# Key product of the rotary embedding on GpSimd: two operations of 512 columns instead of one of 1024

### What is the reference?

```python
xn = _layernorm(x)
q, k, v = heads(xn @ wq), heads(xn @ wk), heads(xn @ wv)    # k and v repeated 4 times
logits = heads(xn @ wr)                                     # 4 per head
tk_vals, tk_idx = top_k(logits, 2); tk_w = softmax(tk_vals)
member = one_hot(tk_idx, 4).sum(-2) > 0
pos = cumsum(member, axis=2) - member
for n in range(4):
    c, s = cos_c[pos[..., n]], sin_c[pos[..., n]]
    qr = q * c + _rotate_half(q) * s
    kr = k * c + _rotate_half(k) * s
    scores = where(causal & member[..., n][:, :, None, :], qr @ kr.T * SCALE, NEG)
    outs.append(softmax(scores) @ v)
y = (tk_w[..., None] * take_along_axis(stack(outs, 3), tk_idx[..., None], 3)).sum(3)
return x + y @ wo + ffn(xn)
```

### What was edited?

`multiply_k` computed the products with cosines (c = 0) and with sines (c = 1) in one operation. Now a loop issues one operation for each, 512 columns wide, one directly behind the other, and the second one carries the signal.

```diff
-                tt(prod_k[:, :, :].rearrange("p c (s i) -> p c s i", s=2),
-                   k_sb[:, kv % 2].rearrange("p c (o i) -> p c o i", o=1).broadcast_to([128, 2, 2, N]),
-                   pair_cs[:, hp % 2].rearrange("p c (s i) -> p c s i", s=2), ALU.mult).then_inc(k_prod, 1)
+                for c in range(2):
+                    last = tt(prod_k[:, c].rearrange("p (s i) -> p s i", s=2),
+                              k_sb[:, kv % 2, c].rearrange("p (o i) -> p o i", o=1).broadcast_to([128, 2, N]),
+                              pair_cs[:, hp % 2, c].rearrange("p (s i) -> p s i", s=2), ALU.mult)
+                last.then_inc(k_prod, 1)
```

### Where does the old version spend its time?

The page is one execution under the profiler, slowest core; times in us unless marked ns, Lnnn a source line. Parts: engine busy times, 40 slices in busy tenths (PEclk is TensorE's granted clock), DMA queues, the critical chain, the costliest instruction groups (busy, mean ns, idle before and its releaser), DMA issues.

```text
span 3028.3 us, 62745 instructions
## 1 busy us (share of the span) xinstructions
PE 2613.7 (86%) x13410; PEld 2040.0 (67%) x13410; DVE 2430.5 (80%) x6211; ACT 2256.4 (75%) x7011; POOL 2152.3 (71%) x2827
## 2 busy tenths in 40 slices
PE   2888888888898889888898988888988898888998
PEld 1666676666776667766676766667766677666776
DVE  4788788887877888788887888878878887888876
ACT  2677777777787778777777877778777777777886
POOL 2777777777776767677776777677777777677785
PEclk9999999999999999999999999999999999999999
DMA  3444443444443444434444444444344444444442
GB/s 102 103 105 107 93 101 93 107 94 106 102 95 90 107 103 97 104 91 106 94 106 97 98 98 103 105 94 106 90 104 103 97 107 94 100 99 100 105 105 62
DMA packets 160875, 300.49 MB, mean 99 GB/s; under 512 B 29649, under 2 KB 55761, under 8 KB 160433
## 3 DMA queue, kind: packets, MB, share of 16 engines
q1 hardware_dynamic: 160432, 295.74, 41.7%
HBM read 14.61 MB, written 4.19 MB: 6 GB/s over the span
## 4 chain that ended last, share of the span: by engine, by line
DVE 31%; PE 26%; ACT 22%; issue 18%; DVEq 2%; ACTq 1%; DMA 0%; SPq 0%; POOL 0%; POOLq 0%
PE p_far L425 9%; DVE neg_max L863 6%; PE p_near L435 5%; DVE prod_q L838 4%; PE p_misc L465 3%; DVE ssum L807 2%; PE p_pt L443 2%; DVE smax L803 2%; ACT cs L605 2%; DVE probs L892 2%; ACT hT L611 2%; ACT p_exp L639 2%; ACT probsT L646 2%; ACT p_exp L637 2%; ACT cs L604 2%
## 5 line engine op out<-in xcount | busy, mean ns | idle before, releaser
L425 PE MATMUL p_far<-qk 128*128 128x256 f32 x4096 | 1072.2, 402 | 126.5 <-DVE merged L849 102.1
L425 PEld LDWEIGHTS p_far<-qk 128*128 128x128 f32 x4096 | 777.3, 199 | 288.6 <-DVE merged L849 149.2
L1041 POOL TENSOR_SCALAR_AFFINE_SELECT merged<-merged 128x256 f32<-128x256 f32 x1024 | 415.8, 413 | 743.2 <-DVE merged L849 495.5
L1022 POOL TENSOR_TENSOR prod_k<-k_sb,pair_cs 128x1024 f32<-128x1024 f32 x256 | 604.8, 2362 | 88.5 <-issue 50.7
L863 DVE TENSOR_REDUCE neg_max<-merged 128x2 f32<-128x512 f32 (+1 forms) x1024 | 526.3, 545 | 69.4 <-issue 39.9
L435 PE MATMUL p_near<-qk 128*128 128x256 f32 x2048 | 553.1, 395 | 0.1
L849 DVE TENSOR_TENSOR merged<-p_far,later 128x512 f32<-128x512 f32 x512 | 349.9, 683 | 216.6 <-ACT later L618 156.1
L1051 POOL TENSOR_SCALAR scaled<-exp,recip,wslot 128x128 f32<-128x128 f32 (+1 forms) x1024 | 507.7, 506 | 1.8 <-DVE recip L871 1.2
L618 ACT ACTIVATE later<-p_far 128x512 f32<-128x512 f32 x512 | 303.5, 593 | 175.4 <-PE p_far L425 174.8
L435 PEld LDWEIGHTS p_near<-qk 128*128 128x128 f32 x2048 | 371.5, 202 | 32.2 <-DVE merged L856 0.5
L637 ACT ACTIVATE p_exp<-merged,neg_max 128x128 f32<-128x128 f32 x512 | 189.7, 370 | 271.6 <-DVE probs L892 270.1
(11 more groups left out here) (135 smaller groups left out, 4517.3 us busy)
## 6 DMA issues: line engine op xcount, KB each, us to landing
pair_cs<-cs SPq DMA_DIRECT2D x1024, 128.0 KB, 3.3
qk<-rot SPq DMA_DIRECT2D x512, 256.0 KB
qk<-code SPq DMA_DIRECT2D x512, 16.0 KB
x_ln<-in_L_attn_x_dram SPq DMA_DIRECT2D x32, 128.0 KB, 3.9
x_out<-in_L_attn_x_dram SPq DMA_DIRECT2D x32, 128.0 KB, 2.1
out_dram<-x_out SPq DMA_DIRECT2D x32, 128.0 KB, 3.4
wq_sb<-in_L_attn_wq_dram SPq DMA_DIRECT2D x1, 512.0 KB, 7.9
wo_sb<-in_L_attn_wo_dram SPq DMA_DIRECT2D x1, 512.0 KB, 5.6
```

The source lines that it names most:

```text
L425: last = mm(bank[:, 256 * s:256 * s + 256], q[:, 256 * s + 128:256 * s + 256], key[:, slot_t, :], start=True, stop=True)
L1022: tt(prod_k[:, :, :].rearrange("p c (s i) -> p c s i", s=2), k_sb[:, kv % 2].rearrange("p c (o i) -> p c o i", o=1).broadcast_to([128, 2, ...
L1041: nc.gpsimd.affine_select(out=at, in_=at, pattern=[[0, 2], [-1, 128]], compare_op=ALU.is_ge, fill=low_fill, base=0, channel_multiplier=1). ...
```

### How long did it take before?

| what | value |
|---|---|
| median time (3 runs: 3028.49 to 3030.63) | 3030.1 us |
| time of the profiled execution | 3030.11 us |
| span of the profiled execution | 3028.3 us |
| TensorE busy | 2613.7 us (86%) |
| VectorE (DVE) busy | 2430.5 us (80%) |
| ScalarE (ACT) busy | 2256.4 us (75%) |
| GpSimd (POOL) busy | 2152.3 us (71%) |
| chain that ended last, largest shares | DVE 31%, PE 26%, ACT 22%, issue 18%, POOL 0% |

### What was predicted before the run?

VectorE, TensorE and ScalarE were taken to set the end between them. Of 47 us added to GpSimd, a quarter, 12 us, might reach VectorE, 5 to 8 us after slack: 3035 us, between 3008 and 3050.

### Did it help?

The kernel now needs 0.58% more time.

The changed kernel takes 3049.68 us (median of 5 runs, 3044.9 to 3050.86), beside 3030.63 us for the kernel before in the same comparison. The ratio is 1.0058, with a 95% interval of 1.0044 to 1.0072: slower by some 18 us.

A forecast was written before the change was run, and what follows sets the result against it.

The forecast's parts named there:

- GpSimd time: Key product on GpSimd: two operations of 512 columns instead of one of 1024, some 0.19 us more, 256 times.
- stalls on the memory: Small VectorE operations stand still while GpSimd works on operands in the same memory; 6 us at most, inside the total.
- strongest rival: VectorE gets in between the halves: second xn ends about 1.2 us earlier, about 3005 us; faster by over 0.2%: 0.27.
- Two products cost about 2548 ns, 47 us in all.: On GpSimd, two products of 512 columns replace one of 2362 ns; 256 of them add 47 us.
- A quarter of GpSimd's extra time gets through, by the scaling; 5 to 8 us.: Delay passes mask waits to the scaling VectorE waits on: 12 us on VectorE, 5 to 8 us after other slack.
- xn, VectorE's normalized input, is not let in between the two halves of the product, and ends later.: On VectorE beside GpSimd's product, xn ends 0.19 us later, 32 times: 6 us at most.
- The two rotations: Back-to-back GpSimd operations; a VectorE sum of 32 columns took 2.40 us, ending with the second, not let in between.

### Why the forecast had the right side and the wrong cause

**The outcome and its main cause.** The kernel became slower by a ratio of 1.0058, about 18 us, and some 16 us of it come from where GpSimd's loop now lies in its code, above all where it begins, and not from the longer product. Splitting the product put ten more instructions ahead of the loop. After each of the 13 jumps back GpSimd then waited for instructions 2.0 us longer (77.3 us in all instead of 50.7 us), with one more instruction transfer per jump (318 instead of 305). With ten idle increments put ahead of the loop and the product left whole, the kernel took 3046.45 us beside 3032.12 us, the same ratio of 1.0058, though its wait at the head is longer still (93.8 us in all), so that the equal ratio is in part chance. With the product split and the loop's head moved on by sixteen more instructions it took 3033.23 us beside 3032.12 us, ratio 1.0004 (0.9995 to 1.0014).

In the traces an iteration of two batches takes 1.29 us longer in the changed kernel than in that one, 13 x 1.29 = 16.8 us. Of it 0.63 us lie in the two steps around the jump back. Another 0.27 us come near the end of the loop, where a mask of GpSimd starts 0.88 us instead of 0.59 us after its merge; this too goes with the place of the code, as it appears in the two kernels whose code lies 26 instructions further on there, the changed one and one with the product left whole and 26 idle increments, and in no other. A further 0.27 us lie in steps whose length follows TensorE's clock (5.3 to 5.6 us with 3.4 us at the lower level of 1.2 GHz, 6.1 to 6.9 us with 6.8 us); whether that is a consequence is not shown. The clock is not the main cause: it is at the lower level for 283.1 us in the changed kernel, and for 293.2 us in the one with the head moved, which is as fast as before. The Trainium skill (Runtime: NRT & Kernel Launch, Instruction fetch mechanics) says that a taken branch whose target is not in the window at hand has to wait for the fetch of the target's page; the 13 "issue" waits, all at the loop's head, agree.

**3035 us, between 3008 and 3050; measured 3049.68 us.** The side was right. The range held by 0.3 us, and the loss of 18 us is over three times the 5 us forecast, so this is luck as much as insight. The step that failed is the list of what the change adds: it had GpSimd time and stalls on the memory, and no term for the place of the code, which was the largest, some 16 us. The range also began at 3008 us, above the 3005 us that the forecast itself gave for its strongest rival, VectorE getting in between the two products.

**"Two products cost about 2548 ns, 47 us in all."** Nearly right: 2505 ns, 36.6 us in all.

**"A quarter of GpSimd's extra time gets through, by the scaling; 5 to 8 us."** The path was wrong, and the size, 8.5 us as it turned out, a little above. VectorE's wait for the scaling did not grow (47.8 us before, 47.3 us after). The 0.14 us got through where a small VectorE operation stands until the rotations end: smax and ssum, a maximum and a sum of 32 columns, went from 2206 to 2348 ns and from 2406 to 2546 ns, and the two steps got longer by 0.14 us each. It appears in step 2 of 31 batches and in step 4 of 30, 61 x 0.14 = 8.5 us. Split only in steps 6, 8, 10 and 12, behind whose rotations no such operation stands, the product lengthened neither those steps nor these two. The Trainium skill (SBUF — State Buffer, Who interferes with whom) says that a VectorE instruction with two inputs in SBUF contends with a GpSimd instruction that reads there, and that the later one fully blocks; ssum agrees, 2.54 us when it began with a rotation and 0.23 us when it began 0.15 us ahead of one; here it stood through two rotations. That last case is the first batch after the change, whose step became 1.9 us shorter by it. The next step of that batch took another 2.3 us less, with TensorE's clock at 2.4 GHz throughout, where it had been at 1.2 GHz for 6.8 us before.

**"xn, VectorE's normalized input, is not let in between the two halves of the product, and ends later."** Wrong. Its longest instance fell from 2410 to 1326 ns and its mean from 1341 to 840 ns, 32 us less in all: two products take 2505 ns together, so VectorE did get in between. The two rotations, which the forecast took as evidence, did not let ssum in; a pair of operations on one engine can do either.

**"If VectorE gets in, the time is about 3005 us."** The condition came true and the gain did not. The step that holds xn has the same length as before, 6.31 us at the median, and VectorE's wait for the far scores of TensorE rose from 43.2 us (36 times) to 61.1 us (63 times). That wait is 43 to 48 us in the five kernels whose product in this step is whole, and 59 to 65 us in the three where it is split, so part of what xn gave back went into it.

**What stays open.** With 26 increments and the whole product, the loop's head lies where it lies with the split and sixteen increments, and yet the product followed the jump after an "issue" wait of 3.4 us on average instead of 4.0 us (43.6/13 and 51.9/13) and caught the cast of VectorE, with 3051.35 us beside 3036.67 us as the result. One difference is that the jump back lies 16 instructions earlier there, as the loop has one product where the split one has two; how that brings the product forward is not shown. Another is that a small operation that is caught at the head stands for up to 2.4 us behind a whole product and for 1.3 us behind a half. Nor is it shown why TensorE's clock is at its lower level for 16.8 us behind the last merge after the change and for 4.4 us before; that end is 3.6 us longer, and as long in the kernel with the head moved.

### What carries over to other kernels?

In a kernel with a loop, adding or removing instructions on an engine moves the loop's head in its code, and on an engine whose first work after the jump is waited for that can outweigh the change itself. Compare the "issue" wait at the loop's head and the count of instruction transfers before believing that an edit was good or bad. A low count is no all-clear: with 304 transfers and a short wait the kernel with 26 increments still took 3051.35 us beside 3036.67 us. A few idle instructions ahead of the loop tell the effect of an edit from that of its place, if several numbers of them are tried: with the product left whole, 10, 26 and 128 gave ratios of 1.0058, 1.0056 and 1.0002, a spread as large as the effect of the change. Price a longer GpSimd operation at the places where a small VectorE operation ends with GpSimd's, and price a shorter stall only if nothing else is waited for in that step.

### What did the runs show of the hardware that had not been expected?

- Ten instructions that do no work, run once ahead of a loop with 13 jumps back, cost a ratio of 1.0058 (3046.45 beside 3032.12 us); 128 of them cost nothing measurable (1.0002, 0.9988 to 1.0017).
- After a jump back, a later product delayed the masks and an earlier one caught VectorE's small operations: the kernels as fast as the one before have "issue" waits of 3.9 to 4.0 us on average; at 3.4 us a cast of 0.23 us took 2.36 us, and at 5.9 and 7.2 us step 0 was longer by 0.83 and 1.87 us.
- 26 instructions more on GpSimd ahead of a place in the loop, whether idle or working, delayed a mask there by 0.29 us in each of 13 iterations (0.59 to 0.88 us behind its merge); 10, 34, 42 and 128 did not.
- Back-to-back GpSimd operations sometimes let VectorE in between (xn at most 1326 ns beside two products of 1275 ns) and sometimes not (ssum 2546 ns beside two rotations).
